# Attention on 64 rows of TensorE throughout, with the softmax division done through DMAs and VectorE

**Trace summary.** How to read it: one execution, slowest core, us unless ns; L and a number is a source line. 1 busy time by engine, 2 the same in 40 slices (tenths; PEclk the granted TensorE clock), 3 DMA queues, 4 the chain that set the end, 5 groups by cost and what they waited for, 6 DMA issues and landing times.

```text
span 1388.9 us, 20682 instructions; the slowest of 8 cores (1385.2 to 1388.9 us)
## 1 busy us (share of the span) xinstructions
PE 1301.8 (94%) x6912; PEld 523.3 (38%) x6912; DVE 646.3 (47%) x965; ACT 878.9 (63%) x1168; POOL 127.5 (9%) x112
## 2 busy tenths in 40 slices
PE   3559999999999999996999999999999999999996
PEld 1224444444444444442333333333333333333332
DVE  7513838383838383442333444444343344443433
ACT  1222424242424242421899999999999999999993
POOL 3101111111112020121000000000000000000000
PEclk9889999999999999998999999999999999999998
DMA  9994434343525261763505014142141221502212
GB/s 219 185 153 134 136 119 151 112 158 90 180 87 182 67 203 67 159 180 110 115 1 155 31 46 139 47 127 73 47 139 46 76 95 62 153 1 92 76 46 91
DMA packets 58396, 151.09 MB, mean 109 GB/s; under 512 B 4420, under 2 KB 22852, under 8 KB 56248
## 3 DMA queue, kind: packets, MB, share of 16 engines
q1 hardware_dynamic: 40760, 101.53, 23.6%
q0 software_dynamic: 17536, 48.24, 13.4%
HBM read 106.76 MB, written 57.67 MB: 118 GB/s over the span
## 4 chain that ended last, share of the span: by engine, by line
PE 82%; ACT 7%; DMA 6%; issue 2%; another core or an unknown queue 1%; DVE 1%; POOL 1%; SPq 0%; ACTq 0%; DVEq 0%; POOLq 0%
PE ps L623 37%; PE ps L736 16%; PE ps L728 10%; PE ps L684 7%; PE ps L697 6%; ACT W L603 6%; DMA W<-v_w 3%; PE ps L750 1%; PE ps L721 1%; DMA B<-x 1%; PE ps L794 1%; PE ps L614 1%; DMA y_scr<-B 1%; ACT W L600 1%
## 5 line engine op out<-in xcount | busy, mean ns | idle before, releaser
L603 ACT ACTIVATE W<-ps 128x1024 bf16<-128x1024 f32 x512 | 501.9, 1024 | 15.5 <-PE ps L728 7.4
L623 PE MATMUL ps<-W,B 128*128 128x512 bf16 x1536 | 340.5, 383 | 30.4 <-DMA W<-wv_t 14.4
L736 PE MATMUL ps<-W,vs 128*128 128x512 bf16 x1024 | 310.1, 385 | 1.5 <-ACT W L603 1.5
L623 PEld LDWEIGHTS ps<-W,B 128*128 128x128 bf16 x1536 | 150.8, 99 | 214.7 <-issue 40.1
L623 PE MATMUL ps<-B,W 128*128 128x512 bf16 x1024 | 228.0, 381 | 2.1 <-DVE B L392 1.6
L489 DVE COPY W<-ps 128x512 f32<-128x512 f32 x64 | 44.3, 692 | 382.1 <-PE ps L736 382.1
L684 PE MATMUL ps<-B,W 128*128 128x512 bf16 x512 | 152.2, 390 | 9.4 <-DVE B L477 6.0
L623 PEld LDWEIGHTS ps<-B,W 128*128 128x128 bf16 x1024 | 99.9, 98 | 121.4 <-issue 5.4
L579 ACT ACTIVATE B<-ps 128x512 f32<-128x512 f32 x64 | 38.2, 597 | 155.9 <-PE ps L623 155.9
L697 PE MATMUL ps<-W 128*128 128x512 bf16 x448 | 135.1, 381 | 0.0
L736 PEld LDWEIGHTS ps<-W,vs 128*128 128x128 bf16 x1024 | 63.6, 98 | 114.5 <-issue 93.5
(11 more groups left out here) (67 smaller groups left out, 993.8 us busy)
## 6 DMA issues: line engine op xcount, KB each, us to landing
B<-x SPq DMA_DIRECT2D x64, 512.0 KB, 6.5
y_scr<-B POOLq DMA_DIRECT2D x32, 512.0 KB, 3.3
B<-y_scr SPq DMA_DIRECT2D x32, 512.0 KB, 13.7
out<-B POOLq DMA_DIRECT2D x32, 512.0 KB, 3.3
B<-v_scr SPq DMA_DIRECT2D x30, 324.0 KB
v_scr<-B SPq DMA_DIRECT2D x24, 384.0 KB, 2.5
xnT_scr<-B SPq DMA_DIRECT2D x8, 1024.0 KB, 11.7
B<-xnT_scr SPq DMA_DIRECT2D x8, 1024.0 KB, 4.8
```

The costliest lines, as they stand in the source:

```text
L603: a.activation(pbuf[g % 4], src, AF.Exp).then_inc(e_done, 1)
L623: inst = pe.matmul(bank(group_bank(n)), weights(i), moving(i), start=(i == 0), stop=(i == 7))
L736: inst = pe.matmul(bank(4 + h), vs[:, g * 1536 + pr * 192 + 64 * h: g * 1536 + pr * 192 + 64 * h + 128], pbuf[g % 4][:, h * 512:(h + 1) * ...
```

**Old kernel.**

| what | value |
|---|---|
| time, median of 3 runs | 1389.93 us (1389.77 to 1390.7) |
| profiled execution, span | 1388.9 us, the slowest of 8 cores (1385.2 to 1388.9) |
| PE busy | 1301.8 us, 94% |
| ACT busy | 878.9 us, 63% |
| DVE busy | 646.3 us, 47% |
| chain that ended last | PE 82%, ACT 7%, DMA 6% |
| 60 us of attention (1000 to 1060 us) | PE 60.00, ACT 57.42, DVE 26.43 us busy, granted clock 1.00, DMA share 0.33 |
| one pair, from one copy of the weighed values to the next | 1000.57 to 1011.79 us: 11.22 us |

**Computes.**

```python
xn = layernorm(x)                                  # x: 8 x 4096 x 1024
x = x + attention(xn) + ffn(xn)

# attention, 16 heads of 64:
q = heads(xn @ q_w) * sigmoid(unity_scale);  k = heads(xn @ k_w);  v = heads(xn @ v_w)
scores = einsum('bhqd,bhkd->bhqk', q, k) / 8
allowed = (j % 4 == 0) | (abs(i - j) <= 8)
out = softmax(where(allowed, scores, -inf)) @ v
return out @ o_w + o_b

# ffn: xr, xk mix each token with the one before it
return sigmoid(xr @ W_r) * (square(relu(xk @ W_k)) @ W_v)
```

**Modification.** Every matmul of attention takes 64 rows, except the first 8 fills and the last 8 output projections. Two of them, on different halves of the rows and into different banks, are issued side by side; the halves are crossed in a second pass, so that each bank collects both. The weighing of a group is spread over two steps, and fills run in twos. The division leaves ScalarE for all but the last two pairs: a row of sums is spread over 128 partitions by small DMAs, VectorE takes the reciprocal of 128x8, and the result goes through DRAM and back, broadcast over 64 partitions. The buffers of the division are doubled, and scaling is done one pair later. The other loads and stores of attention move from the queue of SyncE to that of GpSimd. The diff, cut to its core:

```diff
+DIVIDE_AT = 5
+WEIGHED = ((7,), (), (0, 1), (0, 1, 2), (2, 3), (3, 4), (4, 5), (5, 6), (6, 7))
+FILLED = (3, 3, 0, 0, 2, 2, 2, 2, 2)
...
+        for p in range(NPAIR - 2):
+            i = p % 2
+            if p >= 2:
+                sp.wait_ge(inverted, p - 1)
+            for h, av in enumerate((ava, avb)):
+                row = 64 if h == 0 else 0
+                sp.wait_ge(av_evac, 2 * p + h + 1)
+                sp.dma_start(out=sums[i][:, 4 * h:4 * h + 4],
+                             in_=av[i][row:row + 1, :].rearrange("o (p j) -> o p j", j=4)
+                             ).then_inc(sums_ld[i], 16)
+            sp.wait_ge(inverted, p + 1)
+            sp.dma_start(out=inv_scr[p].rearrange("h (p j) -> p h j", j=4),
+                         in_=inverse[i].rearrange("p (h j) -> p h j", h=2)).then_inc(inv_st[i], 16)
+            sp.wait_ge(inv_st[i], 16 * (p // 2 + 1))
+            if p >= 2:
+                sp.wait_ge(attn_done, 2 * (p - 1))
+            for h in range(2):
+                sp.dma_start(out=rec[i][64 * h:64 * h + 64, :],
+                             in_=inv_scr[p, h:h + 1, :].broadcast_to((64, 512))).then_inc(rec_ld[i], 16)
 
...
         def take_fill(n):
             what, t, j = fill_of(n)
-            v.wait_ge(fill_ps, n + 1)
+            v.wait_ge(fill_ps, n + 2 if 8 <= n < NFILL - 8 and n % 2 == 0 else n + 1)
             if what == "q":
...
         def take_weighed(p):
             v.wait_ge(av_ps, p + 1)
-            if p >= 1:
-                v.wait_ge(attn_done, 2 * p)
-            v.tensor_copy(ava, bank(4)).then_inc(av_evac, 1)
-            v.tensor_copy(avb, bank(5)).then_inc(av_evac, 1)
+            if p >= 2:
+                v.wait_ge(attn_done, 2 * (p - 1))
+            v.tensor_copy(ava[p % 2], bank(4)).then_inc(av_evac, 1)
+            v.tensor_copy(avb[p % 2], bank(5)).then_inc(av_evac, 1)
+
+        def invert_sums(p):
+            v.wait_ge(sums_ld[p % 2], 32 * (p // 2 + 1))
+            if p >= 2:
+                v.wait_ge(inv_st[p % 2], 16 * (p // 2))
+            v.reciprocal(inverse[p % 2], sums[p % 2]).then_inc(inverted, 1)
 
         def scale_heads(p):
             t, pr = divmod(p, 8)
             c = slice(pr * 512, (pr + 1) * 512)
-            v.wait_ge(rec_done, p + 1)
-            v.tensor_mul(attnT[t % 2][0:64, c], ava[0:64, :], rec[0:64, :]).then_inc(attn_done, 1)
-            v.tensor_mul(attnT[t % 2][64:128, c], avb[64:128, :], rec[64:128, :]).then_inc(attn_done, 1)
+            if by_scratch(p):
+                v.wait_ge(rec_ld[p % 2], 32 * (p // 2 + 1))
+            else:
+                v.wait_ge(rec_done, p - NPAIR + 3)
+            v.tensor_mul(attnT[t % 2][0:64, c], ava[p % 2][0:64, :],
+                         rec[p % 2][0:64, :]).then_inc(attn_done, 1)
+            v.tensor_mul(attnT[t % 2][64:128, c], avb[p % 2][64:128, :],
+                         rec[p % 2][64:128, :]).then_inc(attn_done, 1)
 
...
                     take_weighed(p - 1)
-                    spread = pair_fills(*divmod(p - 1, 8))[1]
-                    if spread is not None:
-                        take_fill(spread)
+                    n = pair_fills(p - 1)
+                    if n is not None:
+                        take_fill(n)
+                        take_fill(n + 1)
                 v.wait_ge(e_done, 9 * p + 2)
                 v.tensor_mul(bpm[p % 2][0:108, :], bp[p % 2][0:108, :], mask).then_inc(band_masked, 1)
-                before = pair_fills(t, pr)[0]
-                if before is not None:
-                    take_fill(before)
-                if p >= 1:
+                if p >= 1 and by_scratch(p - 1):
+                    invert_sums(p - 1)
+                if p >= 2:
+                    scale_heads(p - 2)
+                if p == NPAIR - 1:
                     scale_heads(p - 1)
...
         def divide(p):
 
+            r = rec[p % 2]
             a.wait_ge(av_evac, 2 * (p + 1))
-            a.activation(lnd[0:64, :], ava[64:128, :], AF.Ln).then_inc(ln_done, 1)
-            a.activation(lnd[64:128, :], avb[0:64, :], AF.Ln).then_inc(ln_done, 1)
-            a.wait_ge(ln_done, 2 * (p + 1))
-            if p >= 1:
-                a.wait_ge(attn_done, 2 * p)
-            a.activation(rec, lnd, AF.Exp, scale=-1.0).then_inc(rec_done, 1)
+            a.wait_ge(attn_done, 2 * (p - 1))
+            a.activation(r[0:64, :], ava[p % 2][64:128, :], AF.Ln).then_inc(ln_done, 1)
+            a.activation(r[64:128, :], avb[p % 2][0:64, :], AF.Ln).then_inc(ln_done, 1)
+            a.wait_ge(ln_done, 2 * (p - NPAIR + 3))
+            a.activation(r, r, AF.Exp, scale=-1.0).then_inc(rec_done, 1)
 
...
+                if g == 4:
+                    a.wait_ge(weighed, 7 * p + 2)
                 a.activation(pbuf[g % 4], src, AF.Exp).then_inc(e_done, 1)
-            if k == 2 and p >= 1:
+            if k == DIVIDE_AT and p == NPAIR - 1:
                 divide(p - 1)
...
+        def half_fill(n, i, half):
+
+            what, t, j = fill_of(n)
+            rows = slice(64 * half, 64 * half + 64)
             if what == "q":
-                if j == 0:
-                    pe.wait_ge(xq_ld, 16 * (t + 1))
-                for i in range(8):
-                    inst = pe.matmul(bank(6 + n % 2),
-                                     wq[:, i * 1024 + j * 128: i * 1024 + (j + 1) * 128],
-                                     xnq[:, i * 512:(i + 1) * 512], start=(i == 0), stop=(i == 7))
-                    if i == 7:
-                        inst.then_inc(fill_ps, 1)
-                    yield
+                weights = wq[rows, i * 1024 + j * 128: i * 1024 + (j + 1) * 128]
+                moving = xnq[rows, i * 512:(i + 1) * 512]
             else:
-                f, half = divmod(j, 2)
-                if t == 0 and j == 0:
+                f, side = divmod(j, 2)
+                weights = attnT[t % 2][rows, i * 512 + f * 128: i * 512 + (f + 1) * 128]
+                moving = wo[rows, i * 1024 + side * 512: i * 1024 + (side + 1) * 512]
+            first = i == 0 and half == n % 2
+            last = i == 7 and half != n % 2
+            inst = pe.matmul(bank(6 + n % 2), weights, moving, start=first, stop=last,
+                             skip_group_check=True)
+            if last:
+                inst.then_inc(fill_ps, 1)
+            elif i == 7 and half == 1:
+                inst.then_inc(half_filled, 1)
+
+        def two_fills(n):
+
+            pe.wait_ge(fill_evac, n)
+            what, t, j = fill_of(n)
+            if what == "q" and j == 0:
+                pe.wait_ge(*((xq_ld, 32) if t == 1 else (xq2_ld, 16 * (t - 1))))
+            if what == "o" and j == 0:
+                if t == 0:
                     pe.wait_ge(wo_ld, 16)
-                if j == 0:
-                    pe.wait_ge(attn_done, 16 * (t + 1))
-                for i in range(8):
-                    inst = pe.matmul(bank(6 + n % 2),
-                                     attnT[t % 2][:, i * 512 + f * 128: i * 512 + (f + 1) * 128],
-                                     wo[:, i * 1024 + half * 512: i * 1024 + (half + 1) * 512],
-                                     start=(i == 0), stop=(i == 7))
-                    if i == 7:
-                        inst.then_inc(fill_ps, 1)
-                    yield
+                pe.wait_ge(attn_done, 16 * (t + 1))
+            for i in range(8):
+                half_fill(n, i, 0)
+                half_fill(n + 1, i, 1)
+                yield
+            pe.wait_ge(half_filled, n // 2 - 3)
+            for i in range(8):
+                half_fill(n + 1, i, 0)
+                half_fill(n, i, 1)
+                yield
 
...
-        def weigh(p, g):
+        def weigh(p, g, crossed):
+
             pr = p % 8
-            for h in range(2):
+            for rows, h in ((slice(0, 64), int(crossed)), (slice(64, 128), int(not crossed))):
+                first = g == 0 and not crossed
+                last = g == 7 and crossed
                 inst = pe.matmul(bank(4 + h),
-                                 vs[:, g * 1536 + pr * 192 + 64 * h: g * 1536 + pr * 192 + 64 * h + 128],
-                                 pbuf[g % 4][:, h * 512:(h + 1) * 512],
-                                 start=(g == 0), stop=(g == 7))
+                                 vs[rows, g * 1536 + pr * 192 + 64 * h: g * 1536 + pr * 192 + 64 * h + 128],
+                                 pbuf[g % 4][rows, h * 512:(h + 1) * 512],
+                                 start=first, stop=last, skip_group_check=True)
             return inst
 
-        def weigh_band(p):
+        def weigh_band(p, crossed):
             t, pr = divmod(p, 8)
-            if pr == 0:
-                pe.wait_ge(bv_ld[t % 2], 64 * (t // 2 + 1))
-            pe.wait_ge(band_masked, p + 1)
             for c in range(4):
-                for h in range(2):
+                for rows, h in ((slice(0, 64), int(crossed)), (slice(64, 108), int(not crossed))):
                     w = c * 1536 + pr * 192 + 64 * h
```

(173 more changed lines are left out.)

1 line of the change is left out of this document (removed).

**Predicted.** TensorE (9.2 us of slots) and ScalarE (9.1 us) nearly fill a pair, with the late mask holding middle pairs at 10.1 us. Savings of 53 us (48 middle pairs) and 32 us (16 outer) make 85 us: 1305 us, range 1266 to 1340.

**Effect.** Run time went up by 0.6%.

| | before | changed |
|---|---|---|
| time, undisturbed runs | 1389.93 us (1389.64 to 1390.7) | 1398.32 and 1398.41 us |
| ratio to before | | 1.006, 95% interval 1.0041 to 1.0079 |
| span of the slowest core | 1388.9 us | 1396.8 us |
| spans of the eight cores | 1385.2 to 1388.9 us | 1373.1 to 1396.8 us |
| PE, ACT, DVE busy | 1301.8, 878.9, 646.3 us | 1238.4, 768.8, 645.2 us |

The forecast was 1305 us; the kernel became 0.6% slower, although PE has 63 us and ACT 110 us less to do.

A forecast was written before the change was run, and what follows sets the result against it.

The forecast's parts named there:

- Two half matmuls on different row halves run together, and the changes of row form vanish: TensorE in each attention pair: half matmuls pair up as scores do, slot count stays, row-form changes of about 0.1 us go.
- Ordinary middle pairs at 10.1 us, held by the late mask: 48 middle-tile pairs: mask wanted at 3.9 us, ready at 4.3, then 5.8 us of matmuls; 1.1 us saved each, 53 us.
- The forecast's own terms for VectorE: VectorE in a middle pair: fills awaited until 2.1 us, emptied in about 0.7 each, band masked in 0.68: ready at 4.3.
- the 9.2 us of slots: TensorE per pair: 9 slots for scores, 16 weighing, 16 projection, 2 band; 43 of 0.213 us.
- The 16 pairs of the outer tiles fall by 2.0 us each, 32 us: Outer-tile pairs have half the fills and come down from 11.2 to 9.2 us, 32 us together.
- The round trip of the division has half a pair of slack: Division's small transfers: 4 KB ones expected to land in much less than 4.8 us; double buffers leave half a pair.
- The strongest way to be slower: three landings in a row longer than a pair, in all 62 pairs: SyncE's three transfers at 4.8 us each, 14.4 us, exceed the pair; 62 times 3.2 us, about 1588 us; slower: 0.08.

**Why the prediction was wrong.**

The forecast was 85 us faster, 1305 us. The kernel became 0.6% slower, 1398 us against 1390. The main cause: at the start of a tile of queries the division's small transfers run beside some 20 us of large loads (rows of y, the band's keys and values), where two of them took 9.12 and 11.96 us in place of 2.7 and 2.0, and VectorE waits for the sums before it may copy the next pair's values. The first pair of a middle tile takes 14.5 to 19.2 us instead of 11.2. With the transfers and the reciprocal left out, and all large loads in place, the kernel took 1347.9 us against 1393.05 us for the kernel before, ratio 0.968; no pair but the last then took over 10.8 us. That ratio makes about 1345 us of the 1390, a gain of 45 us. So without the stalls, too, the forecast would have been 40 us short and the time above its range of 1266 to 1340 us: its terms for the middle pairs and for the outer tiles were too large as well.

Point by point:

- *Two half matmuls on different row halves run together, and the changes of row form vanish.* Right. Five slots take 1.08 us, 0.216 us each. With 128-row matmuls put back under the same division they took 1.29 us, and the kernel 3.3% more than the kernel before: each change of row form costs 0.10 us. The Trainium skill, TensorEngine Tiling (Array Packing), Key Properties, says that changing the tiling mode drains TensorE and that different tiles can work in parallel. The trace agrees with both: 0.10 us a change, and two half matmuls in 0.216 us.
- *Ordinary middle pairs at 10.1 us, held by the late mask.* The mechanism was right and the size short. (The forecast's own terms for VectorE, 2.1, twice 0.7 and 0.68 us, add up to 4.2 us and not to its 4.3.) The trace has TensorE wait 0.44 us for the mask. The pairs took 10.44 to 10.50 us, 0.35 us above the forecast. With the mask put before the fills they took 9.83 us. Even that is 0.6 us above the 9.2 us of slots; in the timeline it stands as gaps of 0.1 to 0.25 us between groups of matmuls in the first steps of the pair, and what each of them waits for was not followed up.
- *The 16 pairs of the outer tiles fall by 2.0 us each, 32 us.* Wrong, and this term came from a misreading. They were taken to last 11.2 us before like the rest; the trace before has 10.30 us for nearly all of them. The Exp itself was priced at 1.01 us, but that was the pace that TensorE set in the middle tiles. In the outer ones the timeline before has it at 0.92 us, start to start:

```profile
680.17 1.07 ACT L600 ACTIVATE W<-ps 108x1024 bf16<-108x1024 f32 x1
681.09 1.06 ACT L603 ACTIVATE W<-ps 128x1024 bf16<-128x1024 f32 x1
```

  Nine of 0.92 us and 1.9 us of division are 10.2 us. With the division left out the outer pairs took mostly 9.83 us: 0.5 us each, not 2.0.
- *The round trip of the division has half a pair of slack.* This is the step that failed. The slack was there: in the pair before a long one VectorE still stood idle for 4.50 us after it had used the sums. The step expected short landings, and the medians bear it out: 2.0, 2.7 and 3.0 us, 7.7 us together, do fit in 10.4 us. It did not ask what else is under way. At a tile's start the DMA engines are 90% busy or more for sixteen microseconds, and there the store of the inverses took 9.12 us and the next transfer of sums, issued behind it, 11.96 us, 21 us for two of three transfers. From the copy of the sums to their landing 16.2 us passed in place of 2.6. The same loads stood in the kernel before, issued from SyncE's queue, with no engine waiting on a small transfer meanwhile. The Trainium skill, DMA: Bandwidth & Descriptors, Issuing engines are not separate DMA queues, says that transfers run on the same 16 DMA engines and interleave whichever engine started them. The trace agrees: the loads were issued by GpSimd and the small transfers by SyncE, and one of these took 11.96 us in place of 2.0. With the loads issued from another queue than GpSimd's, the new division was not tried.
- *The strongest way to be slower: three landings in a row longer than a pair, in all 62 pairs.* The chain named was the right one, but at the wrong place: it was too long around the tile starts and not in all 62 pairs, and so cost about 50 us and not 200.

The account by pairs, summed from copy to copy over 63 pairs: before 693.8 us; without the division 653.9, which is 40 us less where 85 were forecast; with it 706.1, which is 52 us more again. That is 12 us over before; attention started 4 us earlier in the profiled execution, and the spans differ by 8 us.

The stalls grow with what is issued together. With the transfers left out, the first pair of tile 1 took 9.8 us and those of tiles 2 to 6 10.5 us. With them, the first pair of a tile took 9.8 to 12.0 us over the cores with only the band's keys (0.8 MB) at its start, 10.5 to 14.5 us with only the rows of y (2.0 MB), 11.2 to 15.8 us with keys and values (2.1 MB), and 13.1 to 19.8 us with all of them (4.1 MB). With the band loaded for two tiles only, and used again by the others, the whole kernel took 1369.9 us (ratio 0.988). With the value blocks spread over four pairs nothing was gained: y, the keys and one value block (3.2 MB) still stood together, and the first pairs of tiles 2 to 6 took 13.6 to 18.3 us. Six of its cores took 1381 to 1393 us, inside the 1373 to 1397 us of the changed kernel's eight; the other two, at a lower granted clock, took 1404 and 1405 us.

The gain was also one that needs both halves of the change. With 64 rows and the division on ScalarE in every pair it took 1466 us, since TensorE, late from the mask, then stood another 1.68 us behind the division; with the new division and 128 rows, 1438.9 us (ratio 1.033), with the long pairs at the tile starts and middle pairs of 11.27 us. The first number belongs to this order of steps, with the division in step 5 and the mask behind the fills; another order of the same halves was not tried.

**What to carry to other kernels.**

A chain of small transfers between two engines' instructions is to be priced at its landing under the heaviest load that can be under way, not at its median; and the instruction that waits for it belongs behind whatever the other engines need next, or a pair later; neither was tried here. When one engine's pace is read from a trace, take it from a stretch where that engine had no one to wait for: start to start, not the length of an instruction. Two engines that are each nearly full add their waits when one's wait falls behind the other's, so look at where in the period each stands still as well as at its sum of work.

**What the runs showed of the hardware.**

- A transfer of 2 KB in 16-byte pieces landed in 2.0 us in the median and in 12.0 us beside loads from another queue, with the share of the DMA engines at 0.73 or more until 2 us before the landing.
- A change between 64-row and 128-row matmuls cost 0.10 us, and pairs of 64-row matmuls kept 0.216 us a pair over whole steps.
- After 8.7 us without a matmul TensorE came back at a granted clock of 0.50, its lower level of 1.2 GHz. Four half matmuls of the weighing then took 1.04 us in place of 0.61. The pairs right behind the long ones took 11.0 to 11.9 us in place of 10.5; the clock is part of that, how much was not worked out.
- The stall differs from core to core of one run. The eight spans lay 23.7 us apart with the small transfers and 5.2 us apart without them, and the slowest core is the one that counts.
